# Cross attentions that normalise and open group by group in their own block, and experts' returns scaled on ScalarE

### What does this kernel compute?

```python
x = x + L0_xattn(layernorm(x), ctx)   # 16 heads of 8, biases: softmax(q k / sqrt(8)) v, then Wo
x = x + L0_attn(layernorm(x))         # 16 heads of 64, causal
x = x + L0_ffn(layernorm(x))          # 7 experts, top 1, and a shared expert
x = x + L1_xattn(layernorm(x), ctx)   # the same attention without biases
x = x + L1_attn(layernorm(x))         # rotated q and k, top-32 mask over 32 keys
x = x + L1_ffn(layernorm(x))          # 9 experts, top 2
# layernorm(x) = (x - mean) / sqrt(var + 1e-5)
# swiglu(h)    = (silu(h @ w1.T) * (h @ w3.T)) @ w2.T
```

### What does the change do?

Both normalising blocks ahead of the cross attentions go: the attention's block takes in their work, and TensorE turns the rows, projects the queries of a group and the first values and keys in turn, with ScalarE copying between them. The scores of the first sequence come before the second half of the first tile's projections. At the start, the loads have an order of their own, ScalarE zeroes one of the two big value buffers and makes the first high part. The second attention's weights and its first two contexts are split by GpSimd at the end of the first experts' block, and loaded there. In both experts' blocks ScalarE multiplies the returned rows of the last choice by their gates, and VectorE adds four tiles in one instruction; in the first experts the shared expert's updates are interleaved with these. The diff, cut to its core:

```diff
+def split_weights(nc, pool, s, B, W):
+    W["wait_wkvv"](pool)
+    nc.gpsimd.tensor_copy(B.whi[:, :, :], W["wkvv"][:, :, :]).then_inc(s["w_split"], 1)
+    pool.wait_ge(s["w_split"], 1)
+    nc.gpsimd.tensor_tensor(B.wlo[:, :, :], W["wkvv"][:, :, :], B.whi[:, :, :].bitcast(F32),
+                            ALU.subtract).then_inc(s["w_split"], 1)
+    pool.wait_ge(s["w_split"], 2)
+def prepare_cross(nc, s, B, W):
+    def pool_work(pool):
+        split_weights(nc, pool, s, B, W)
+        for t in range(2):
+            wait(pool, s["ctx_split"], 2 * t)
+            split_high(nc, pool, s, B, t, t)
+            split_low(nc, pool, s, B, t, t)
+    def loads(sp):
+        for t in range(2):
+            load_context(sp, s, B, W, t)
+    return pool_work, loads
+def cross_attention(nc, cx, norms, name, X, XNT, con, W, s, B, loads, opening=None):
...
-            load_context(sp, s, B, W, 1)
-            with sp.Fori(2, T) as t:
+            loads(sp)
+            with sp.Fori(3, T) as t:
...
-            pool.wait_ge(s["q_ready"], 4)
+            if opening:
+                nc.gpsimd.memset(zero[:, :], 0.0).then_inc(opening.zeroed, 1)
+                nc.gpsimd.memset(VB[0][:, :, :, :, :], 0.0).then_inc(opening.zeroed, 1)
+                pool.wait_ge(opening.zeroed, 2)
+                split_weights(nc, pool, s, B, W)
+                split_low(nc, pool, s, B, 0, 0)
+                pool.wait_ge(s["ctx_split"], 2)
+                split_high(nc, pool, s, B, 1, 1)
+                split_low(nc, pool, s, B, 1, 1)
+                pool.wait_ge(s["ctx_split"], 4)
+                opening.wait_constants(pool)
+            pool.wait_ge(s["q_ready"], 1)
             for b in range(BT):
                 wait(pool, s["qbd_ready"], b)
+                if b == 2:
+                    spread_values(0, 0, 0)
+                    pool.wait_ge(s["v_pool"], 1)
                 queries(0, 0, b)
-            pool.wait_ge(s["qbd_ready"], 4)
-            split_high(nc, pool, s, B, 1, 1)
-            split_low(nc, pool, s, B, 1, 1)
-            pool.wait_ge(s["ctx_split"], 4)
-            for h in range(2):
-                wait(pool, s["v_pool"], h)
-                spread_values(0, 0, h)
+            pool.wait_ge(s["q_ready"], 4)
+            if opening:
+                pool.wait_ge(opening.vb_zeroed, 1)
...
-            nc.scalar.activation(table[:, :], con["positive"], ACT.Exp, scale=-1.0)
-            for h in range(2):
-                value_copies(0, 0, h)
-                key_copies(0, 0, h)
-            for h in range(2):
-                spread_values(0, 0, h)
+            def normalised_row(n):
+                t = NB * n + NB - 1
+                nc.scalar.activation(XN[:, t, :], X[:, t, :], ACT.Identity, bias=shift[:, t:t + 1],
+                                     scale=rstd[:, t:t + 1]).then_inc(norms.xn_act, 1)
+            def turned_rows(n):
+                act.wait_ge(norms.xt_ready, stage * NG + n + 1)
+                nc.scalar.copy(XNT[:, group(n)], oacc[n % 2][:, :]).then_inc(s["xnt_ready"], 1)
+            if opening:
+                act.wait_ge(opening.zeroed, 1)
+                nc.scalar.copy(VB[1][:, :, :, :, :].rearrange("p k j g d -> p (k j g d)"),
+                               zero[:, :].broadcast_to([P, BT * KB * J * G * DH])).then_inc(opening.vb_zeroed, 1)
+                act.wait_ge(s["ctx_loaded"], 32)
+                nc.scalar.copy(ctx_hl[0][:, :, :], B.ctx_raw[:, :, :]).then_inc(s["ctx_split"], 1)
+                W["wait"](act)
+            nc.scalar.activation(table[:, 0:1], zero[:, :], ACT.Sqrt)
+            act.wait_ge(norms.square_ready, stage + 1)
+            nc.scalar.activation(rstd[:, :], rvar[:, :], ACT.Sqrt).then_inc(norms.rstd_ready, 1)
+            act.wait_ge(norms.shift_ready, stage + 1)
+            normalised_row(0)
+            value_copies(0, 0, 0)
+            normalised_row(1)
+            turned_rows(0)
+            key_copies(0, 0, 0)
+            normalised_row(2)
+            turned_rows(1)
+            normalised_row(3)
+            turned_rows(2)
+            turned_rows(3)
+            nc.scalar.activation(table[:, 1:2], zero[:, :], ACT.Exp)
+            if opening:
+                act.wait_ge(opening.zeroed, 2)
+                act.wait_ge(opening.vb_zeroed, 1)
+            spread_values(0, 0, 0)
+            value_copies(0, 0, 1)
...
+                    if b == 0 and first:
+                        key_copies(0, 0, 1)
...
-            for c in range(4):
+            if opening:
+                for t in range(T):
+                    if t % (T // 2) == 0:
+                        opening.wait_x(dve, t // (T // 2))
+                    last = norms.take(nc, X, t)
+                last.then_inc(norms.stats_ready, 1)
+                dve.wait_ge(norms.stats_ready, 1)
+            for t in range(T):
+                last = nc.vector.bn_aggr(mv[:, t, :], norms.stats[:, t, :])
+            chain = Chain(dve, norms.step, norms.steps)
+            chain.then(last)
+            chain.then(nc.vector.tensor_scalar_add(rvar[:, :], mv[:, :, 1], EPS))
+            norms.steps += chain.n
+            nc.vector.reciprocal(rvar[:, :], rvar[:, :]).then_inc(norms.square_ready, 1)
+            dve.wait_ge(norms.rstd_ready, stage + 1)
+            nc.vector.scalar_tensor_tensor(shift[:, :], mv[:, :, 0], -1.0, rstd[:, :], ALU.mult,
+                                           ALU.mult).then_inc(norms.shift_ready, 1)
+            for n in range(NG):
+                for t in range(NB * n, NB * n + NB - 1):
+                    last = nc.vector.tensor_scalar(XN[:, t, :], X[:, t, :], mv[:, t, 0:1], rstd[:, t:t + 1],
+                                                   ALU.subtract, ALU.mult)
+                last.then_inc(norms.xn_dve, 1)
...
+            def turn_rows(n):
+                pe.wait_ge(norms.xn_dve, stage * NG + n + 1)
+                pe.wait_ge(norms.xn_act, stage * NG + n + 1)
+                wait(pe, s["xnt_ready"], n - 1)
+                for k in range(NB):
+                    last = nc.tensor.transpose(oacc[n % 2][:, k * P:(k + 1) * P], XN[:, n * NB + k, :], con["ident"])
+                last.then_inc(norms.xt_ready, 1)
+            def queries(c):
+                pe.wait_ge(s["xnt_ready"], c + 1)
+                if c < 2:
+                    pe.wait_ge(s["k_ready"], c + 1)
+                else:
+                    pe.wait_ge(s["q_ready"], c - 1)
+                nc.tensor.matmul(pj[c % 2][:, :], wq[:, :], XNT[:, group(c)], start=True, stop=True).then_inc(s["q_mm"], 1)
...
-            for h in range(2):
-                project(0, 0, h, 1)
-                project(0, 0, h, 0)
-            pe.wait_ge(s["q_ready"], 4)
+            pe.wait_ge(s["w_split"], 2)
+            project(0, 0, 0, 1)
+            if opening:
+                opening.wait_constants(pe)
+            turn_rows(0)
+            project(0, 0, 0, 0)
+            turn_rows(1)
+            if opening:
+                W["wait"](pe)
+            queries(0)
+            turn_rows(2)
+            queries(1)
+            turn_rows(3)
+            queries(2)
+            queries(3)
+            score(0, 0, 0)
+            project(0, 0, 1, 1)
+            project(0, 0, 1, 0)
             def tile(t, p, first, last):
                 for b in range(BT):
-                    score(t, p, b)
+                    if not (b == 0 and first):
+                        score(t, p, b)
...
+            if next_pool:
+                next_pool(pool)
...
+            if next_loads:
+                next_loads(sp)
...
+            c = choices - 1
+            for n in range(T // 4):
+                act.wait_ge(returned[n], returns + 16 * choices)
+                for t in range(4 * n, 4 * n + 4):
+                    last = nc.scalar.activation(back[c][:, t, :], back[c][:, t, :], ACT.Identity,
+                                                scale=R.gate[:, c, t:t + 1])
+                last.then_inc(s["back_scaled"], 1)
...
-            for k in range(SB):
+            for k in range(min(SB, 2)):
                 shared_update(k)
             for n in range(T // 4):
                 if SB:
                     dve.wait_ge(s["y_done"], since["y_done"] + NT + n + 1)
                 dve.wait_ge(returned[n], returns + 16 * choices)
-                for c in range(choices):
-                    if c:
-                        dve.wait_ge(s["x_updated"], since["x_updated"] + n + 1)
+                if choices == 2:
                     for t in range(4 * n, 4 * n + 4):
-                        last = nc.vector.scalar_tensor_tensor(X[:, t, :], back[c][:, t, :], R.gate[:, c, t:t + 1],
+                        last = nc.vector.scalar_tensor_tensor(X[:, t, :], back[0][:, t, :], R.gate[:, 0, t:t + 1],
                                                               X[:, t, :], ALU.mult, ALU.add)
-                    if c < choices - 1:
-                        last.then_inc(s["x_updated"], 1)
```

(120 more changed lines are left out.)

### Where does the old version spend its time?

One profiled execution on the slowest core, in us unless ns is written; L12 is line 12 of the kernel. 1 busy time (PEld: TensorE's weight loads), 2 busy tenths in 40 slices (PEclk: granted clock), 3 DMA queues, 4 the chain that ended last, 5 costly groups with the idle time before them and its releaser, 6 DMA issues. The chain is left out here.

```text
span 1095.9 us, 40085 instructions
## 1 busy us (share of the span) xinstructions
PE 910.0 (83%) x14496; PEld 776.9 (71%) x14497; DVE 776.7 (71%) x1789; ACT 633.1 (58%) x2005; POOL 635.0 (58%) x709
## 2 busy tenths in 40 slices
PE   2799999999679999978797499999899977359982
PEld 1687777787568888864597388888778744359972
DVE  6677878787767777737265678888788877656544
ACT  2789888988543444324341478887887842214330
POOL 4888888888322222203673488888888800037772
PEclk9899999999899999978799689999999979559996
DMA  7111101100130000010112611011111000101124
GB/s 228 27 36 41 35 22 39 38 19 21 30 146 2 0 0 0 1 39 1 30 50 66 232 41 43 23 36 39 27 31 39 3 2 1 39 24 49 49 49 137
DMA packets 24808, 47.53 MB, mean 43 GB/s; under 512 B 5088, under 2 KB 16736, under 8 KB 24096
## 3 DMA queue, kind: packets, MB, share of 16 engines
q1 hardware_dynamic: 20768, 38.43, 11.7%
q0 software_dynamic: 3968, 8.13, 2.8%
HBM read 39.34 MB, written 7.21 MB: 42 GB/s over the span
## 5 line engine op out<-in xcount | busy, mean ns | idle before, releaser
L428 ACT ACTIVATE x_probs<-x_sc,x_nmax 128x257 f32<-128x257 f32 x512 | 236.0, 474 | 67.2 <-DVE x_nmax L495 64.8
L572 PE MATMUL x_sc<-x_kt,x_qbd 128*128 128x257 f32 x1024 | 253.2, 391 | 4.0 <-ACT x_probs L428 2.6
L503 DVE STREAM_TRANSPOSE x_probsT<-x_probs 128x512 f32<-128x512 f32 x256 | 179.6, 701 | 82.4 <-ACT x_probs L428 79.5
L572 PEld LDWEIGHTS x_sc<-x_kt,x_qbd 128*128 128x128 f32 x1024 | 179.3, 191 | 38.9 <-ACT x_probs L428 13.6
L495 DVE TENSOR_REDUCE x_nmax<-x_sc 128x2 f32<-128x514 f32 x256 | 165.0, 674 | 23.3 <-PE x_sc L572 22.3
L307 POOL TENSOR_TENSOR x_qbd<-x_qt,consts 128x512 f32<-128x512 f32 x128 | 136.0, 1063 | 40.0 <-DVE x_qt L449 9.6
L1226 POOL DMA_INDIRECT f_rows<-inbox,source x62 | 62.9, 1014 | 108.3 <-POOLq L962 87.1
L408 ACT COPY cross_vb<-x_vs 32x512 f32<-32x512 f32 x192 | 117.3, 611 | 3.1
L591 PE MATMUL x_oacc<-x_probsT,cross_vb 128*32 128x32 f32 x8192 | 98.2, 199 | 11.3 <-DVE x_probsT L503 10.5
L428 ACT ACTIVATION_READ_ACCUMULATOR x_probs<-x_sc,x_nmax 128x1 f32 x512 | 103.9, 203 | 0.0
L558 PE MATMUL x_pj<-cross_ctx_hl,cross_whi 128*128 128x258 f32 x256 | 81.8, 341 | 26.0 <-POOL cross_ctx_hl L204 24.0
(11 more groups left out here) (235 smaller groups left out, 1788.6 us busy)
## 6 DMA issues: line engine op xcount, KB each, us to landing
cross_ctx_raw<-in_ctx SPq DMA_DIRECT2D x64, 258.0 KB, 3.8
w<-in_f_w SPq DMA_DIRECT2D x1, 3456.0 KB, 12.7
w<-in_f_w SPq DMA_DIRECT2D x1, 3072.0 KB, 10.2
inbox<-rows SPq DMA_DIRECT2D x2, 1024.0 KB, 5.7
rows<-f_outbox SPq DMA_DIRECT2D x8, 256.0 KB, 4.5
w<-in_f_w SPq DMA_DIRECT2D x1, 1728.0 KB, 17.5
w<-in_f_w SPq DMA_DIRECT2D x1, 1536.0 KB, 13.5
x<-in_x SPq DMA_DIRECT2D x2, 512.0 KB, 4.6
```

Source lines behind the costliest of these rows:

```text
L428: nc.scalar.activation(probs[q][:, j, :], sc[j // 2][:, j % 2, 0:KV], ACT.Exp, bias=nmax[q][:, j:j + 1], accum_out=sums[q][:, j:j + 1]).th ...
L503: nc.vector.transpose(probsT[q][:, 2 * h:2 * h + 2, :], probs[q][:, 2 * h:2 * h + 2, 0:256]).then_inc(s["p_transposed"], 1)
L572: last = nc.tensor.matmul(sc[j // 2][:, j % 2, 0:KV], qbd[p][:, b, G * j:G * (j + 1), :], KT[p][:, b, 0:KV], start=True, stop=True)
```

### How fast was the old version?

| what | value |
|---|---|
| median of 3 runs | 1098.43 us (1098.38 to 1101.34) |
| the profiled execution | 1097.86 us, its span 1095.9 us |
| busy in the span | PE 910.0, DVE 776.7, ACT 633.1, POOL 635.0 us |
| mean granted clock of TensorE | 0.923 of full speed |
| low part of a context's split on POOL (L204) | 2377 ns, the mean of 32 |
| first cross attention's block opens | 23.6 us |
| last scatter of the first experts ends on POOL | 588.5 us |
| last row statistics of the first experts end on DVE | 605.7 us |
| second normalising block opens | 606.0 us |

### Faster or slower?

Change in run time: -1.1%.

| | before | after |
|---|---|---|
| median | 1099.88 us (4 runs, 1098.38 to 1101.96) | 1087.15 us (4 runs, 1085.93 to 1088.65) |
| profiled execution, its span | 1097.86, 1095.9 us | 1085.93, 1083.9 us |
| mean granted clock of TensorE | 0.923 | 0.928 |

The ratio is 0.9893, 95% interval 0.9879 to 0.9908. The 1087.15 us lies just inside the upper end of the range; the gain is 12.7 us by the medians and 12.0 us by the spans, where 20.7 us were summed up.

The account below looks back on a forecast made before the run. The prediction took three seams, each waiting for one chain, to bound the kernel, so savings there come off the end. Gains of 11 + 8 + 1.7 = 20.7 us gave 1078 us, range 1069 to 1088.

Parts of the forecast that it names:

- First opening: First cross attention's start: first exponential at 25 us instead of 35.8, through earlier row scales and group-by-group projections; gain 11 us.
- Second opening: Second cross attention's start: first exponential at 623.5 us instead of 630.5, gain 7 us, and 1 more from a missing wait.
- The extra 1 us from the missing wait: Behind the second attention's first exponential: TensorE no longer waits 4.2 us for the second context's split; gain 1 us.
- Interleaved shared updates: First experts' block: shared updates interleaved with four-tile additions gain nothing, since GpSimd ends later.
- Last experts: Last experts' end: four of VectorE's eight 1.14 us groups become additions of about 0.55 us; gain 1.7 us.
- The strongest way to a slower time: Context reload pushes experts' block end to some 620 us, ScalarE's chain saves nothing in both openings: 1103 us; slower, chance 0.04.

### Why the prediction had the direction and missed the size

The main cause of the measured gain is the opening of the first cross attention: with that part alone changed the kernel took 0.9887 of the time before (0.9861 to 0.9914), and the whole change takes 0.9893 (0.9879 to 0.9908). The 8 us forecast for the second attention did not come, because the experts' block ahead of it grew by as much as the attention's opening shrank.

- *First opening, 11 us.* It was argued that VectorE's small operation on the variances and its row scaling wait for GpSimd's zeroing and splits, and that TensorE's projections wait for a block end. That held: the small operation fell from 2.79 to 0.17 us, twelve row scalings from 7.76 to 3.15 us, and the first exponential came at 26.5 us instead of 35.8, where 25 was forecast. So 9.3 of the 11 us came there. That the opening still brought 11 in this trace is in part luck: the second sequence's exponentials came 11.0 us earlier, because TensorE's wait of 5.8 us for the second context's split gave way to one of 1.7 us for ScalarE's key copies, and because its granted clock, which stood at half from 36.7 to 43.5 us before, no longer fell. The sum had no term for either in this opening. In the traces of two kernels with the same opening (the preparation moved into the attention's block, and the experts' part put back) the clock fell twice there, for 3.4 us each, and the second sequence came only 8.3 us earlier than before the change. In the trace of the whole change the attention's last GpSimd work came 11.1 us earlier. The Trainium skill, "SBUF — State Buffer", section "SBUF: two separate sides", says that the port pair which VectorE shares with GpSimd is an exclusive lock, which one of them holds for a whole instruction while the other is blocked. The two pairs of durations agree with it, and in the kernel before the small operation ended at 12.59 us, right behind GpSimd's zeroing at 12.57.
- *Second opening, 8 us: the step that failed.* It was forecast that GpSimd's preparation, the splits of the second attention's weights and first two contexts, would end 20.5 us after the first experts' last scatter and hold that block for 3 us. It ended 24.7 us after it, and the next block opened 28.6 us after it, where it had been 17.5: 11.1 us lost, not 3. Three terms were too small. The first context landed 10.9 us after the scatter, not 7.5: its load stands in line behind four loads of returned rows, was issued only 3.4 us after the scatter, and took up to 6.8 us to land, where the median of the context's loads there is 4.1. The second load took 4.7 us, not 4, and the splits 9.1, not 8.8. And GpSimd's drain, the instruction that ends its part of the block, took 3.7 us more and was not in the sum at all: in the kernel before it ended at 592.2 us, hidden under VectorE's work to 605.7.
- *The second opening itself.* From block start to first exponential it took 13.5 us, forecast 14.5, against 24.5 before: an 11.0 us gain, which the 11.1 us ate. The extra 1 us from the missing wait for the second context's split did not come either. The second sequence's exponentials follow 5.3 us after the first, 5.5 before, because TensorE now waits for ScalarE's key copies (1.8 us), which stand behind the first exponentials.
- *What shows it.* With the second attention's part alone put back the kernel took 0.9833 of the time before (0.9805 to 0.9862), less than with it. With the preparation moved into the attention's own block it took 0.982 (0.9793 to 0.9847); with the first context loaded before the rows return, 0.9826 (0.9798 to 0.9853). All three are faster than the whole change (0.9893), and where the landing was taken off the chain the next block opened 20.5 us after the last scatter instead of 28.6.
- *Interleaved shared updates, nothing.* Right for the whole change, since GpSimd ends later. But the experts' part is worth something once GpSimd does not hold the block: with the second attention's part put back the block opened 13.6 us after the last scatter, 3.9 us sooner than before the change, and the kernel took 0.9833 of the time before, where the first opening alone took 0.9887.
- *Last experts, 1.7 us.* About 0.8 us came (last scatter to end, 17.3 to 16.5 us). ScalarE's four tiles took 1.28 us, less than the 1.65 used, but both engines then waited for the returned rows' landing, to 1075.5 us for the second group. With the experts' part alone put back no difference in time could be shown (0.9876, 0.9841 to 0.991).

The strongest way to a slower time, that GpSimd's chain pushes the block end far back, was the right danger; it took back the second opening's gain and no more. What stays open is small. Of the lead of 12.5 us over the kernel before at the first experts' last scatter, 11.2 us were left at the last experts' last scatter. Of the missing 1.3 us, 1.1 fell between the last experts' first indirect transfer and their last scatter, 106.7 us before and 107.8 us after; this stretch, whose code is the same in all seven kernels, took 105.8 to 107.8 us over their traces, so the loss is no more than it varies by.

### What carries over to other kernels?

Work that is moved ahead into another block's end is only free while the engine that does it would not be the last one there: sum its whole chain (place in the load queue, landing, work, a second landing when there is one raw buffer, and the engine's drain) against the engine that ended the block before. A gain at the next block's start and a loss at this block's end are one number; measure from the last event that both kernels share, here the last scatter, to the first exponential. When parts of a change act at different places, put each back alone: here one part of three gave as much as the whole, and the second attention's part hid what the experts' part is worth.

### What did the runs show of the hardware?

- A drain of GpSimd at the end of a block with indirect transfers is long, whenever the last of them was issued. It lasted 3.66 to 3.68 us beyond GpSimd's last operation in all seven traces at the end of the first experts (44 indirect transfers) and 6.60 us at the end of the last experts (80), against 0.07 us in blocks without any: about 0.083 us for each transfer. In the changed kernel the last indirect transfer ended 24.7 us before that last operation did, and SyncE, which waits for all scatters to land, had gone on to the next loads at 577.3 us, 23.4 us before it; so this is no wait for the transfers to land. That it goes by their number is read from these two blocks and was not tested by itself.
- TensorE's granted clock at a stage's start is not the same in every execution. With the same code of the first attention it stood at 2.4 GHz from 17 or 18 us up to 283 us in three traces, and fell to 1.2 GHz for 3.4 us once (from 28.8 us) or twice (from 23.5 and 30.3, and from 23.9 and 30.7 us) in three others. The second sequence's exponentials started at 31.8 to 31.9 us without a fall, at 32.9 with one and at 34.4 to 34.5 with two. A gain of a few us read from one trace can hold as much of that.
- VectorE's four-tile addition, 0.67 us alone, took 2.40 us beside GpSimd's low split, in the kernel that loads the first context early: the split ran from 583.16 to 585.53 us, the addition from 583.69 to 586.09, 0.56 us beyond it. Both read two inputs from SBUF. By the Trainium skill, "SBUF — State Buffer", section "SBUF: two separate sides", a VectorE operation with two inputs in SBUF is locked out by a GpSimd operation that reads SBUF and started first, and the trace agrees.
